# Four products on GpSimd, index tables on VectorE and gate weights by DMA in a deformable-convolution and mixture-of-experts kernel

### What does this kernel compute?

```python
x = x + dcn_v2(ln_c(x), w_off, b_off, w_dcn)    # ln_c: over channels, eps 1e-6
t = to_tokens(x)                                # [4, 256, 64]
t = t + ffn(ln_t(t))                            # ln_t: over channels, eps 1e-5
x = from_tokens(t)

def dcn_v2(x, w_off, b_off, w_dcn):             # 3x3, nine taps
    om = conv3x3(x, w_off) + b_off              # 27 channels: 9 x (dy, dx), 9 masks
    mask = sigmoid(om[:, 18:])
    sampled = bilinear_sample(x, ys, xs) * mask # position of pixel and tap plus offset, zero outside
    return einsum('bckhw,ock->bohw', sampled, w_dcn.reshape(O, C, 9))

def ffn(xf):                                    # 8 experts, top 2
    top_w, top_i = top_k(xf @ Wg + bg, 2)
    w_dense = sum(one_hot(top_i, 8) * softmax(top_w)[..., None], axis=1)
    for e in range(8):
        out += w_dense[:, e:e+1] * (gelu(xf @ W1[e] + b1[e]) @ W2[e] + b2[e])
    return out
```

### Which lines change?

Ten products of spread hats were made on VectorE; four of them (pd2.1, pd3.0, pd3.2, pd2.3) are now made on GpSimd. The index tables that GpSimd built with many small operations come from one count of 128 numbers, which VectorE compares and copies; the base of the offsets is one matmul over 65 rows instead of three over one. The gate weights are no longer spread by matmuls with a selection matrix and evacuated from PSUM; they are written to DRAM (gw) and read back spread over partitions (gr). The normalised tokens are written twice side by side, so one transpose makes both halves of the partitions; ScalarE makes half of the first ones, and evacuates the second ones alone. All order lists and the banks are new. The diff is cut to its core:

```diff
 PE_ORDER = (
-    "baseM0 early4 xnT0 xnT1 conv0 conv1 RM0 RM1 RA1 SL0 RA0 PJ1.1 PJ3.1 PJ0.1 PJ2.0 SX1 SY1.0 SX0 SY1.1 PJ2.1 PJ0.0 PJ3.0 SY0.1 "
-    "M0.3 PJ1.0 M0.4 SY0.0 M0.2 M0.0 M0.1 M1.0 oT0 M1.3 M1.2 xT0 M1.4 gate0 H0.1.0 H0.2.1 H0.1.1 M1.1 H0.0.0 oT1 H0.0.1 wdT0 "
-    "H0.2.0 H0.3.0 sp0.0 O0.0 sp0.1 xT1 O0.2 H1.1.1 gate1 H1.1.0 H0.3.1 O0.1 H1.0.0 wdT1 O0.3 sp1.0 sp1.1 H1.0.1 H1.3.0 H1.2.0 "
-    "H1.2.1 O1.0 H1.3.1 O1.1 O1.2 F0 O1.3.1 O1.3.0 Fa1.1 Fa1.0 F1.1 F1.0 "
+    "baseM0 xnT0 xnT1 early4 conv0 conv1 RA0 RM0 RA1 RM1 SL0 PJ1.1 PJ0.1 PJ0.0 PJ2.0 PJ1.0 SX1 SY1.0 SY1.1 SX0 M0.3 SY0.0 M0.2 "
+    "SY0.1 PJ3.0 M0.4 M0.1 M0.0 PJ3.1 oT0 M1.0 PJ2.1 M1.1 xT0 M1.4 gate0 H0.2.1 H0.0.1 H0.0.0 H0.1.0 M1.2 M1.3 wdT0 H0.1.1 H0.2.0 "
+    "H0.3.1 oT1 O0.0 O0.1 O0.2 xT1 H0.3.0 gate1 H1.1.1 H1.0.1 H1.1.0 H1.0.0 O0.3 wdT1 H1.2.0 H1.2.1 H1.3.0 H1.3.1 O1.0 O1.1 O1.2 "
+    "O1.3.0 O1.3.1 F0 Fa1.0 Fa1.1 F1.0 F1.1 "
 ).split()
...
 DVE_ORDER = (
-    "kz0 kint0 kpick0 stats0 stats1 xn0 xn1 xpu0 xpu1 om0 om1 ksel0 hl0 hlm0 hl1 hlm1 hx2 hm2 psl0 hx3 hm3 hx0 hx1 hm0 ps1.0.1 "
-    "ps1.0.0 pd2.0 ps1.1.1 ps1.1.0 pd3.4 pd2.3 ps0.1.1 ps0.1.0 pd2.2 ps0.0.0 ps0.0.1 pd3.3 pd3.0 xr0 pd3.2 st0 pd2.4 lna0 pd3.1 "
-    "xs0.1 pd2.1 top0 idx0 wd0 xr1 st1 lna1 ss0.0 tmp0.0 xs1.1 tmp0.2 top1 idx1 wd1 tmp0.1 tmp0.3 tmp1.0 tmp1.1 tmp1.2 fin0 "
-    "tmp1.3.1 tmp1.3.0 fin1.1 fin1.0 "
+    "kz0 kzero0 kbase0 stats0 stats1 nb0 kint0 xn0.0 nb1 xn1.0 xpu0 kpick0 xpu1 om0 ksel0 om1 hl0 hlm0 hx0 hx2 hx1 hl1 hm2 hlm1 "
+    "hx3 psl0 hm3 hm0 ps1.0.1 ps1.0.0 ps1.1.1 ps1.1.0 ps0.0.1 ps0.0.0 ps0.1.1 ps0.1.0 pd2.4 pd2.0 pd3.1 xr0 st0 pd2.2 pd3.4 lna0 "
+    "top0 idx0 pd3.3 wd0 xr1 st1 lna1 tmp0.0 tmp0.1 tmp0.2 top1 idx1 wd1 tmp0.3 tmp1.0 tmp1.1 tmp1.2 tmp1.3.0 tmp1.3.1 fin0 fin1.0 "
+    "fin1.1 "
 ).split()
 POOL_ORDER = (
-    "ppick0 peight0 pbase0 rstd0 rstd1 pgsel0 psel0 rstdt0 rstdt1 ya0.1 ya0.2 ya0.3 ya1.1 ya1.2 "
+    "rstd0 rstd1 pd2.1 pd3.0 rstdt0 pd3.2 pd2.3 rstdt1 ya0.1 ya0.2 ya0.3 ya1.1 ya1.2 "
 ).split()
 SP_ORDER = (
-    "wr2 wr3 rd2.0 rd3.4 rd2.3 rd2.2 rd3.3 rd3.0 rd3.2 rd2.4 rd3.1 rd2.1 "
+    "wr2 wr3 rd2.1 rd3.0 rd2.4 rd2.0 rd3.1 rd2.2 rd3.4 rd3.2 rd2.3 rd3.3 gw0 gr0.0 gr0.1 gw1 gr1.0 gr1.1 "
 ).split()
...
+        def read_gates(engine, h, i):
+
+
+            flat = gates[h, :, :].rearrange("(e j) t -> e j t", e=2)[:, 2 * i:2 * i + 2, :].rearrange("e j t -> e (j t)")
+            engine.dma_start(spread[h][:, 2 * i:2 * i + 2, :], flat.unsqueeze(1).broadcast_to([2, O, 2 * HT])).then_inc(gates_spread[h, i], 16)
+
+        def spread_product(engine, name, b, q):
+
+
+            i = SPREAD.index(b)
+            k0, m = chunk_taps(q)[0], len(chunk_taps(q))
+            engine.wait_ge(hats_spread[b, q], 16 * (1 + ST))
+            engine.tensor_tensor(spread_hats[:, i, 1:, k0:k0 + m, :], spread_hats[:, i, 1:, k0:k0 + m, :],
+                                 spread_hats[:, i, 0, k0:k0 + m, :].unsqueeze(1).broadcast_to([P, ST, m, HW]), ALU.mult).then_inc(tap_made[name], 1)
...
+                elif kind == "gw":
+                    sp.wait_ge(wt_ready, upto(f"wts{n[0]}"))
+                    sp.dma_start(gates[n[0], :, :], wt[:, n[0], :]).then_inc(gates_written[n[0]], 16)
+                elif kind == "gr":
+                    sp.wait_ge(gates_written[n[0]], 16)
+                    read_gates(sp, *n)
...
+            pool.iota(count[:, :], pattern=[[1, P]], base=0, channel_multiplier=0,
+                      allow_small_or_imprecise_dtypes=True).then_inc(pool_count, 1)
...
+                elif kind == "pd":
+                    spread_product(pool, "POOL", *n)
...
+                elif kind == "xn":
+                    act.wait_ge(ld_xt[b], 16)
+                    act.wait_ge(nb1_ready, upto(f"nb{b}"))
+                    for t in range(2 * NT * b + NT, 2 * NT * (b + 1)):
+                        last = act.activation(xn[:, t, :, :], xt[:, t, :].unsqueeze(1).broadcast_to([P, 2, C]), ACT.Identity,
+                                              bias=nb1[:, t:t + 1], scale=rs1[:, t:t + 1])
+                    last.then_inc(xn1_saved["ACT"], 1)
...
-                    act.activation(x2s[n[1] * C:(n[1] + 1) * C, 2 * b:2 * b + 2, :].rearrange("p i t -> p (i t)"), own_bank(f"xT{b}", "ACT"), ACT.Copy).then_inc(x2s_saved["ACT"], 1)
+                    act.activation(x2s[:, 2 * b:2 * b + 2, :].rearrange("p i t -> p (i t)"), bank(f"xT{b}"), ACT.Copy).then_inc(x2s_ready, 1)
...
-                    act.activation(wt[:, b, :], bank(f"wdT{b}")[0:GATE_ROWS, :], ACT.Copy).then_inc(wt_ready, 1)
-                elif kind == "selr":
-                    act.wait_ge(pool_chain, 5)
-                    act.activation(sel[:, :, :], sel_f[:, :, :, :].rearrange("r j e o -> r j (e o)"), ACT.Copy).then_inc(sel_ready, 1)
-                elif kind == "ss":
-                    h, i = n
-                    act.wait_ge(spread_done, upto(f"sp{h}.{i}"))
-                    act.activation(spread[h][:, 2 * i:2 * i + 2, :].rearrange("p j t -> p (j t)"), two_banks(f"sp{h}.{i}")[:, :],
-                                   ACT.Copy).then_inc(spread_saved["ACT"], 1)
+                    act.activation(wt[:, b, :], bank(f"wdT{b}")[0:E, :], ACT.Copy).then_inc(wt_ready, 1)
                 elif kind == "g":
...
+                if kind == "kzero":
+                    dve.memset(lrow[:, :, :, :], 0.0)
+                    chained(dve.memset(grow[:, :], 0.0))
+                    for c in range(2):
+                        dve.memset(lrow[32 * c:32 * c + 1, :, 0, c * TAPS:(c + 1) * TAPS], 1.0)
+                    dve.memset(grow[64:65, :], 1.0).then_inc(base_zeroed, 1)
+                elif kind == "kbase":
+                    dve.wait_ge(pool_count, 1)
+                    dve.wait_ge(base_zeroed, 1)
+                    for c in range(2):
+                        row = slice(32 * c, 32 * c + 1)
+                        dve.tensor_copy(grow[row, :].rearrange("p (y x) -> p y x", x=W), count[row, 0:W].unsqueeze(2 - c).broadcast_to([1, H, W]))
+                    for c in range(2):
+                        place = count[64:65, 0:KS].unsqueeze(2 - c).broadcast_to([1, KS, KS]).unsqueeze(1).broadcast_to([1, 2, KS, KS])
+                        last = dve.tensor_scalar(lrow[64:65, :, 0, c * TAPS:(c + 1) * TAPS].rearrange("p i (a b) -> p i a b", b=KS), place,
+                                                 1.0, None, ALU.subtract)
+                    last.then_inc(base_rows, 1)
+                elif kind == "kz":
                     dve.memset(xpad[:, :, 0:HP:HP - 1, :], 0.0)
...
+                elif kind == "nb":
+                    here = slice(2 * NT * b, 2 * NT * (b + 1))
+                    dve.wait_ge(rstd1, upto(f"rstd{b}"))
+                    dve.scalar_tensor_tensor(nb1[:, here], mv1[:, here, 0], -1.0, rs1[:, here], ALU.mult, ALU.mult).then_inc(nb1_ready, 1)
                 elif kind == "xn":
                     dve.wait_ge(rstd1, upto(f"rstd{b}"))
-                    for t in range(2 * NT * b, 2 * NT * (b + 1)):
-                        last = dve.tensor_scalar(xn[:, t, :], xt[:, t, :], mv1[:, t, 0:1], rs1[:, t:t + 1], ALU.subtract, ALU.mult)
-                    last.then_inc(xn1_ready, 1)
+                    for t in range(2 * NT * b, 2 * NT * b + NT):
+                        last = dve.tensor_scalar(xn[:, t, :, :], xt[:, t, :].unsqueeze(1).broadcast_to([P, 2, C]), mv1[:, t, 0:1], rs1[:, t:t + 1],
+                                                 ALU.subtract, ALU.mult)
+                    last.then_inc(xn1_saved["DVE"], 1)
...
-                    pe.wait_ge(lrow_zeroed, 1)
-                    pe.wait_ge(lrow_ready, 2)
-                    pe.wait_ge(pool_grow, 6)
-                    for c in range(3):
-                        last = pe.matmul(bank(step)[:, 0:HW], lrow[:, c, :, :, :].rearrange("p i z j -> p (i z j)"), grow[:, c, :],
-                                         start=(c == 0), stop=(c == 2))
-                    last.then_inc(base_done, 1)
+                    pe.wait_ge(base_rows, 1)
+                    pe.matmul(bank(step)[:, 0:HW], lrow[:, :, :, :].rearrange("p i z j -> p (i z j)"), grow[:, :], start=True, stop=True).then_inc(base_done, 1)
...
-                    pe.wait_ge(xn1_ready, upto(f"xn{b}"))
+                    take_bank(step, (xpad_low, upto(f"xpl{b}")), (xpad_high, upto(f"xpu{b}")), (flat_saved, upto(f"xk{b}.0", f"xk{b}.1")))
+                    pe.wait_ge(pool_const, 2)
+                    wait_saved(pe, xn1_saved, [f"xn{b}.0", f"xn{b}.1"])
                     for j in range(2 * NT):
-                        for z in range(2):
-                            last = pe.transpose(two_banks(step)[0:C, z * 512 + j * P:z * 512 + (j + 1) * P], xn[:, 2 * NT * b + j, :], ident[:, :])
+                        last = pe.transpose(bank(step)[:, j * P:(j + 1) * P], xn[:, 2 * NT * b + j, :, :].rearrange("p h c -> p (h c)"), ident[:, :])
...
```

(151 more changed lines are left out.)

15 lines of the change are left out of this document (1 added, 14 removed), and 10 rows, old and new, of the table ACT_ORDER.

### Where does the old version spend its time?

One profiled execution on the slowest core, in us unless ns is written; L12 is line 12 of the kernel. 1 busy time (PEld: TensorE's weight loads), 2 busy tenths in 40 slices (PEclk: granted clock), 3 DMA queues, 4 the chain that ended last, 5 costly groups with the idle time before them and its releaser, 6 DMA issues.

```text
span 93.2 us, 1707 instructions
## 1 busy us (share of the span) xinstructions
PE 83.8 (90%) x572; PEld 43.0 (46%) x572; DVE 55.7 (60%) x162; ACT 44.7 (48%) x77; POOL 18.2 (20%) x34
## 2 busy tenths in 40 slices
PE   3999999979486899996997999999999999999970
PEld 3979545654114254664555544434352334223540
DVE  5987544595659897946859981566268330033550
ACT  5303929887766302000001196973759459983000
POOL 7698900000000000000050000300000465000820
PEclk9999999999999999999999999999999999999999
DMA  1739400044899999999994000000000000000011
GB/s 30 224 64 369 165 0 7 0 125 126 252 274 269 267 269 270 263 268 278 270 267 111 4 0 0 0 0 0 0 7 0 0 0 0 0 4 0 0 63 56
DMA packets 7144, 10.02 MB, mean 108 GB/s; under 512 B 1440, under 2 KB 3552, under 8 KB 7136
## 3 DMA queue, kind: packets, MB, share of 16 engines
q1 hardware_dynamic: 6992, 9.82, 38.7%
q10 hardware_dynamic: 144, 0.10, 0.4%
HBM read 9.06 MB, written 0.85 MB: 106 GB/s over the span
## 4 chain that ended last, share of the span: by engine, by line
PE 57%; SPq 15%; DMA 10%; DVE 5%; issue 4%; POOL 4%; POOLq 1%; ACT 1%; DVEq 0%
PE banks L951 16%; PE banks L962 12%; DMA spread_hats<-hat_rows 10%; SPq L320 8%; PE banks L783 5%; SPq L317 4%; PE banks L817 3%; PE banks L900 3%; PE banks L915 2%; PE banks L806 2%; PE banks L880 2%; PE banks L942 2%; PE banks L798 2%; POOL rs L363 1%; POOLq L153 1%
## 5 line engine op out<-in xcount | busy, mean ns | idle before, releaser
L543 ACT ACTIVATE at<-banks,b_col 128x512 f32<-128x512 f32 x32 | 19.9, 687 | 8.1 <-PE banks L951 5.7
L951 PE MATMUL banks<-x2s,w_sb 64*128 64x512 f32 x64 | 16.2, 617 | 0.0
L962 PE MATMUL banks<-at,w_sb 128*64 128x512 f32 (+1 forms) x72 | 15.2, 553 | 0.0
L363 POOL TENSOR_TENSOR rs<-ve,power 128x4 f32<-128x4 f32 x4 | 4.4, 1106 | 47.7 <-DVE ve L587 46.6
L573 DVE TENSOR_TENSOR spread_hats<-spread_hats 128x1024 f32<-128x1024 f32 (+1 forms) x10 | 11.1, 1114 | 3.9 <-DMA spread_hats<-hat_rows 3.8
L700 DVE TENSOR_TENSOR at<-banks,x_hats 128x1024 f32<-128x1024 f32 x8 | 9.4, 1218 | 2.4 <-PE banks L865 2.4
L900 PE MATMUL banks<-spread_hats,proj 128*64 128x256 f32 x72 | 8.7, 384 | 0.9 <-issue 0.9
L951 PEld LDWEIGHTS banks<-x2s,w_sb 64*128 64x128 f32 x64 | 5.6, 186 | 6.7 <-issue 5.1
L745 DVE SCALAR_TENSOR_TENSOR x_hats<-banks,b_col,spread 128x512 f32<-128x512 f32 (+1 forms) x5 | 3.2, 644 | 9.1 <-PE banks L962 9.1
L518 ACT ACTIVATE x2s<-banks 64x512 f32<-64x512 f32 x2 | 1.2, 591 | 15.3 <-PE banks L915 15.2
L900 PE MATMUL banks<-at,proj 128*64 128x256 f32 x72 | 8.4, 383 | 0.0
(11 more groups left out here) (109 smaller groups left out, 102.2 us busy)
## 6 DMA issues: line engine op xcount, KB each, us to landing
spread_hats<-hat_rows SPq DMA_DIRECT2D x24, 256.0 KB, 7.1
w_sb<-in_w SPq DMA_DIRECT2D x2, 512.0 KB, 4.5
spread_hats<-hat_rows SPq DMA_DIRECT2D x6, 128.0 KB, 6.0
hat_rows<-hrow SPq DMA_DIRECT2D x4, 128.0 KB
wdcn<-in_w_dcn SPq DMA_DIRECT2D x1, 288.0 KB, 3.4
xt<-in_x_tok SPq DMA_DIRECT2D x2, 128.0 KB, 2.6
xc<-in_x_ch SPq DMA_DIRECT2D x1, 256.0 KB, 5.0
out<-xc SPq DMA_DIRECT2D x1, 128.0 KB, 1.7
```

What stands on the lines that cost most here:

```text
L363: pool.tensor_tensor(dst, src, power[:, 0:src.shape[1]], ALU.pow).then_inc(ready, 1)
L543: act.activation(hid[:, m % H_RING, half, c, :], two_banks(f"H{h}.{j}.{c}")[:, half * 512:(half + 1) * 512], ACT.Gelu, bias=b1_col[:, col: ...
L951: last = pe.matmul(two_banks(step)[:, half * 512:(half + 1) * 512], w1_sb[rows_, j, c * P:(c + 1) * P], x2s[rows_, 2 * h:2 * h + 2, :], st ...
L962: last = pe.matmul(part(bank(step)[O * half:O * half + O, :]), w2_sb[:, j + PAIRS * half, c, :], part(hid[:, (PAIRS * h + j) % H_RING, hal ...
```

### How long did it take before?

| what | value |
|---|---|
| median of three runs | 97.74 us |
| the profiled execution's own time | 94.94 us |
| its span in the profile | 93.2 us |
| busy: TensorE matmul | 83.8 us (90%), 572 instructions |
| busy: TensorE weight load | 43.0 us |
| busy: VectorE | 55.7 us (60%) |
| busy: ScalarE | 44.7 us (48%) |
| busy: GpSimd | 18.2 us (20%) |
| DMA moved | 10.02 MB |
| granted TensorE clock | 1.0 in every stretch |

### Faster or slower?

The kernel now needs 29.0% more time.

The changed kernel takes 124.45 us (median of ten runs, 122.07 to 126.05) against 96.01 us before (ten runs, 94.78 to 99.78): a ratio of 1.290, 95% interval 1.272 to 1.307. Executions of either kernel fall into faster and slower ones, and ratios compare only the faster of each; the profiled execution of the changed kernel, at 127.43 us, is one of the slower.

What follows compares the result with a forecast made beforehand. Bound: TensorE's work (83.79 of 93.20 us busy) and its late feed-forward start. Terms: 4.6 us less work plus 1.5 idle filled, less 1.5 for late gate weights, roughly 4.6 us off; forecast 93.0 us, range 90.0 to 96.5.

Steps and rivals of the forecast that it cites:

- 4.6 us less work on TensorE: On TensorE, dropping gate-spread matmuls, transposes and base matmuls was to save about 1.7 + 1.0 + 0.9 + 1.0 = 4.6 us.
- 1.5 us of its idle time filled: TensorE, with feed-forward transposes starting earlier, was to fill the wait for the last hats with feed-forward matmuls, about 1.5 us.
- gate weights that land late: Before the last folds, gate weights landing late were to cost 1.5 us.
- the gate transfers would hold the tail by 5 us and more: Risk at the tail: two gate transfers in series hold it, ending near 98.5 us; chance of slower 0.07.
- The four pieces of work that the prediction named: On TensorE: gate-spread matmuls 1.7 us, transposes at line 915 1.0, those at line 806 0.9, base matmuls 1.0.
- not to 44: Feed-forward transposes of images 0 and 1, starting at 49.70 us, were to come near 44.
- let the reads of hats land when they did: The ten reads of spread hats, before the normalisation of images 0 and 1, were to land at unchanged times.
- 2.5 estimated: Each of four products moved from VectorE to GpSimd was to take 2.5 us there, hidden between reads.

### Why was the prediction wrong?

The prediction forecast 93.0 us: 4.6 us less work on TensorE and 1.5 us of its idle time filled, less 1.5 us for gate weights that land late. As a risk it named that the gate transfers would hold the tail by 5 us and more, to about 98.5 us. The kernel took 124.45.

**The main cause.** The reads that spread the gate weights from DRAM over the partitions are led by a dimension of 2 (the pair of experts), and such a transfer ran on 2 of the 16 DMA engines. In the profile the DMA share is 0.11 to 0.12 while they run, at 44 to 47 GB/s: the two reads of 512 KB for the first half of the images took 22 us. With the same bytes led by 64 rows the kernel took 90.92 us; led by 62 and 2 rows, 124.72 us; and the old kernel with the slow gate reads alone took 128.59 us where it otherwise took 96.25. The Trainium skill, DMA: Bandwidth & Descriptors, in its section on why a DMA increments its semaphore by 16 and not by 1, says that a transfer uses the largest number of engines up to 16 that divides the slowest dimension of both sides; by that, 2 for a pair, 16 for 64 rows and 2 for 62. The traces agree: the share was 0.12, then 0.59 to 0.67 (over 9 engines in the mean, starts and ends included), then 0.12.

**Where the 36.7 us lie.** The span is 125.6 us with the reads on 2 engines and 88.9 us with reads led by 64 rows. From the issue of the first gate reads to the end it is 64.6 us against 29.9, so 34.7 of the 36.7 us lie there. In that part TensorE was idle for 30.0 us against 3.4, and 7.2 + 6.9 + 6.9 + 6.6 = 27.6 us of it are four waits for weighted sums, or for sums of these, that waited for gate reads. It was also busy for 34.6 us against 26.5, for the same work. That is the clock: its mean over this part was 0.73 of full speed against 1.00. TensorE stood idle for 7.2 us up to 74.5, and from 73.6 to 84.0 us the granted clock was 0.50, the 1.2 GHz level. Over the whole kernel a matmul of the experts' first layer took 732 ns in the mean against 605. So 26.6 us of idle time and 8.1 us of slower matmuls make the 34.7. The other 2.0 us lie ahead of the gate reads; in 1.2 of them TensorE waited for a small VectorE operation that a GpSimd product held up (last section).

**The step that failed** is the term of 1.5 us for gate weights that land late. The prediction gave no working for the 1.5 us; the only price beside it was a weight load of the same 512 KB that landed in 4.5 us. Here bytes alone did not carry a price over: the same 1 MB per half took 22 us or under 8, by the outermost dimension of the reads. In the kernel before, the read of hats, also a broadcast from DRAM, is led by 16, and while it ran the share was 1.05, all engines busy (columns as in the result):

```profile
28.00:33.00 5.00, 3.98 (x28) 2.06 (x30) 4.74 (x6) 2.36 (x4) 0.00 (x0) 1.00 1.05 270
```

The new read has a 2 in the same place, and the diff showed it. The prediction named the right suspect, at 1.5 us in its sum and 5 us and more as its risk, against 27.6 us of waiting.

**The order multiplied it.** Until the first half's weighted sums are made, its outputs hold PSUM banks that the second half's transposes and gate matmuls use; TensorE waited 7.2 and 6.9 us there. On VectorE the same sums stand ahead of the top-two selection of the second half. So a read that is late for the first half also delays the gates of the second, and with them the second pair of reads. The two series of reads could not overlap: the gates of the second half were written at 94.89 us, after the reads of the first had landed at 83.6.

**What was right.** TensorE's work was to fall by 4.6 us: with reads led by 64 rows it is busy for 79.0 us against 83.8 before, 4.8 less. With them the kernel takes 90.92 us, inside the predicted range, and its span is 88.9 us against 93.2, so a gain of the size forecast is there once the reads are not confined to 2 engines. That the sizes agree is in part luck. The four pieces of work that the prediction named fell by 3.7 us (gate-spread matmuls 1.7, base matmuls 1.0, the later transposes 0.8, the first ones 0.2 where 0.9 was forecast), and most of the rest is the experts' matmuls, 1.7 us shorter, which it did not foresee. The 1.5 us of idle time that was to be filled did not come: TensorE's idle time is 9.4 us before and 9.9 with 64 rows.

**What was half right.** The transposes that start the feed-forward part came forward from 49.70 to 47.48 us, not to 44. The prediction let the reads of hats land when they did, but the first was issued at 23.77 us instead of 22.12, as the hats were made later: TensorE now waits 1.4 us for the normalised input, and ScalarE takes the work before the hats in another order; which of the two counts more was not separated. A power on GpSimd after the statistics took 1.91 us where it had taken 1.39; beside it ran two VectorE products of 1.82 us together, where one of 0.68 us had run before. From 8 to 14 us the granted clock was 0.72, with the slow reads and with 64 rows, where it was 1.00 before; the execution with rows by 62 and 2, whose start is the same, shows 1.00 there, so not every execution pays this.

**The products on GpSimd** took 2.36 us each, against 2.5 estimated, and are not the cause of the loss: with the pair leading the gate reads and the products put back on VectorE the kernel took 126.42 us. What they are worth once 64 rows lead the reads stays open: 90.98 us in the median with them on VectorE and 90.92 with them on GpSimd, but one of the four executions with them on VectorE took 88.31, where none with them on GpSimd was under 90.73.

### What carries over to other kernels?

Before pricing a DMA by its bytes, look at the outermost dimension of each side. Led by a pair, or by 62 rows, the reads here kept 2 of 16 engines at work, and the profile showed that as a flat DMA share of 0.12 while every engine waited; led by 64 rows, the same bytes came at 150 to 169 GB/s. So lead a transfer with rows whose number 16 divides, splitting it if need be. When a transfer replaces on-chip work, check also which step stands behind its wait in the in-order queue of the engine that waits, since a late read there delays the next half's transfer as well.
